# Graph attention layer on one core: batched norm statistics, norms one step later, merged halves and a bias on the tensor engine in the node stage

## Chip, cores and metric

One Trainium2 chip, one of its cores. The metric is the device time of one execution in microseconds (us). Engines are called as in the profile: PE (TensorE), DVE (VectorE), ACT (ScalarE), POOL (GpSimd), SP (SyncE, which only issues transfers here).

## What is computed

A graph attention layer with 6250 nodes of 512 features, 8 heads of 64, and 106,250 edges sorted by destination (the arrays that the layer is called with; the sizes that stand inside the reference are not used):

```python
q, k, v = (h @ Wq), (h @ Wk), (h @ Wv)            # each reshaped to (n, H, DK)
e = einsum('ehd,ehd->eh', k[src], q[dst]) / sqrt(DK)
m = segment_max(e, dst); ex = exp(e - m[dst]); z = segment_sum(ex, dst)
a = segment_sum((ex / z[dst])[:, :, None] * v[src], dst).reshape(n, DM)
x1 = layernorm(h + a @ Wo, ln1_g, ln1_b)
f  = relu(x1 @ W1 + b1) @ W2 + b2                 # 512 -> 256 -> 512
L  = layernorm(x1 + f, ln2_g, ln2_b)
out = layernorm(x + L)                            # h is x; this last norm has no gain and no bias
```

## The kernel before

Everything is float32. The projections q, k, v are made first; then the edge stage takes 840 tiles of 128 edges and writes partial sums per run of equal destinations to memory (`parts`: 512 sums, 8 denominators z, 8 maxima m a row, W = 528); a short carry stage joins the runs that cross tile borders (`firsts`). The last stage, the node stage, is the one that changes.

It has 49 tiles of 128 nodes (NT = 49, the last overlaps the one before it). All five engines run their own instruction stream, joined by semaphores, and each does one `step(s)` for s = 0 to NT - 1 + FINISH. In step s an engine works on several tiles at once, each at another phase of its way: tile s - 1 is merged (MERGE), tile s - 2 goes through the attention projection (ATTEND), and so on. Before, the phases are

```python
MERGE, ATTEND, NORM1, FEED, NORM2, NORM3, FINISH = 1, 2, 3, 4, 5, 6, 7
```

so there are 56 steps. Steps 0 to 7 and 48 to 55 are written out, steps 8 to 47 run in a hardware loop of four steps a turn (`loop5`). The order within a step is fixed by the order in the code, one queue an engine:

- POOL: `fetch(s)` first: it waits until DVE has made `attn` of tile s - 2, copies three row numbers (L1471), and issues two indirect gathers, `pa` from `parts` (L1475) and `pb` from `firsts` (L1487). Then `inverse_root` for the first norm of tile s - 3 and for the second norm of tile s - 5: each is a `pow` of one number a partition (L1494) and a multiply (L1497). Then gain and bias of the first norm (L1512, L1515), the gain of the second norm (L1519), and `inverse_root` for the third norm.
- ACT: the exponential for the merge (L1598), the PSUM evacuations of the transposed x1 and attn (L1580), the norm of the output (L1588, then stored by SP), the first norm once `rooted[0]` has come from POOL, the relu, the second norm.
- PE: transposes of x1 and of attn (L1531), x1 @ W1 (L1553), attn @ Wo (L1561), hidden @ W2 (L1568).
- DVE: for each norm an add that makes its input (L1644), `bn_stats` (L1649), `bn_aggr` (L1657) and two one-element operations, negated mean and variance plus epsilon (L1663, L1665). Among them, the merge of tile s - 1: joint maximum (L1678), two differences (L1686, L1688), two products for z (L1708, L1710), their sum, a floor of 1e-30 and the reciprocal (L1722, L1728, L1734), the weights (L1739), `pa` and `pb` times the weights (L1750, L1752), their sum `attn` (L1757). Also `x_two` plus the second norm's bias h2 (L1700), and `x1b` = x1 plus b2 (L1746), which is what the second residual adds.

The only order between engines is that of the semaphores; there is no planner.

Of the kernel before, what the change touches and what calls it, by code (L numbers as in the profile page):

```python
# [5 lines left out]
DK = DM // H  # L6
P = 128
# [35 lines left out]
def build(nc, x, src, dst, Wq, Wk, Wv, Wo, ln1_g, ln1_b, ln2_g, ln2_b, W1, b1, W2, b2, out):  # L43
# [4 lines left out]
    with ExitStack() as ctx:  # L48
# [1178 lines left out]
        vec = {n: sb(f"{n}_sb", [P, DM]) for n in ("g1", "h1", "g2", "h2", "b2")}  # L1227
        with ExitStack() as st:
            w5_in = sem("w5_in")
# [25 lines left out]
            with nc.Block() as block:  # L1255
                @block.sync
                def _(sp):
# [8 lines left out]
                    for n, a in (("g1", ln1_g), ("h1", ln1_b), ("g2", ln2_g), ("h2", ln2_b), ("b2", b2)):  # L1266
                        sp.dma_start(vec[n][:, :], a.unsqueeze(0).to_broadcast([P, DM])).then_inc(w5_in, 16)
                    sp.wait_ge(w5_in, 9 * 16)
# [5 lines left out]
                def _(g):  # L1274
# [5 lines left out]
                                          base=DK - 1, pattern=[[-1, DM]], channel_multiplier=DK))  # L1280

# [33 lines left out]
                @block.scalar  # L1315
                def _(act):
                    act.wait_ge(diff_ready, 2)
                    act.activation(keep[:, :], keep[:, :], ACT.Exp).then_inc(exp_ready, 1)
                    act.activation(take[:, :], take[:, :], ACT.Exp).then_inc(exp_ready, 1)
# [50 lines left out]
        with ExitStack() as st:  # L1370
            half_neg = sb("half_neg", [P, 1], f32, st)
            ring = lambda n, name, shape, dt=f32: [sb(f"{name}{i}", shape, dt, st) for i in range(n)]
            rows5 = ring(2, "rows5_", [P, 3], i32)
            pa, pb = ring(2, "pa", [P, W]), ring(2, "pb", [P, W])
            x_one, x_two = ring(2, "x_one", [P, DM]), ring(2, "x_two", [P, DM])
            top_m = ring(2, "top_m", [P, H])
            diff, wgt, zz = ring(2, "diff", [P, 2, H]), ring(2, "wgt", [P, 2, H]), ring(2, "zz", [P, 2, H])
            attn = ring(2, "attn", [P, DM])
            aT, x1T, hT = ring(2, "aT", [P, 4, P]), ring(2, "x1T", [P, 4, P]), ring(2, "hT", [P, 2, P])
            r1 = ring(2, "r1", [P, DM])  # L1380
            x1 = ring(2, "x1_", [P, DM])
            x1b = ring(4, "x1b", [P, DM])
# [5 lines left out]
            mv = [ring(2, f"mv{i}_", [P, 2]) for i in range(3)]  # L1388
            rstd = [ring(2, f"rstd{i}_", [P, 2]) for i in range(3)]
# [5 lines left out]
            added, moments, powered, rooted, normed = (  # L1395
                [sem(f"{n}{i}") for i in range(3)] for n in ("added", "moments", "powered", "rooted", "normed"))
            x1_ready, x1b_ready, y2_ready = sem("x1_ready"), sem("x1b_ready"), sem("y2_ready")
            x1_turned, x1T_ready = sem("x1_turned"), sem("x1T_ready")
            h_done, hT_ready, f_done = sem("h_done"), sem("hT_ready"), sem("f_done")
            pconst = sem("pconst")  # L1400
            rows_copied, gained, d5_turn = sem("rows_copied"), sem("gained"), sem("d5_turn")
            topped, shifted, sum_step = sem("topped"), sem("shifted"), sem("sum_step")
# [4 lines left out]
            MERGE, ATTEND, NORM1, FEED, NORM2, NORM3, FINISH = 1, 2, 3, 4, 5, 6, 7  # L1407
# [3 lines left out]
            def loop5(eng, one):  # L1411

                for s in range(2 * RING5):
                    one(s, s % RING5)
                with eng.Fori(2 * RING5, NT - RING5, RING5) as s:
# [5 lines left out]
            assert (NT - 1) % RING5 == 0  # L1421

# [13 lines left out]
            with nc.Block() as block:  # L1436
                @block.sync
                def _(sp):
                    def step(s, k):
# [5 lines left out]
                        t, q = s - NORM2, (k - NORM2) % 2  # L1445
# [15 lines left out]
                def _(g):  # L1461
                    g.memset(half_neg[:, :], -0.5).then_inc(pconst, 1)
                    topa, topb, topm = g.to_reg(NULL_A), g.to_reg(NULL_B), g.to_reg(NULL_MORE - 1)
                    most = g.value_load(most_runs[P - 1:P, 0:1])
                    g.wait_ge(pconst, 1)

                    def fetch(t, q):
# [7 lines left out]
                        g.indirect_dma_start(out=pa[q][:, :], out_offset=None, in_=parts[:, :],  # L1475
# [3 lines left out]
                        with g.If(most >= FEW):  # L1479
                            g.wait_ge(a_in[q], seen(t, q))  # L1480
                            g.sem_inc(go5, 1)
                            g.indirect_dma_start(out=pa[q][:, :], out_offset=None, in_=more_parts[:, :],
# [4 lines left out]
                        g.indirect_dma_start(out=pb[q][:, :], out_offset=None, in_=firsts[:, :],  # L1487
                                             in_offset=bass.IndirectOffsetOnAxis(ap=rows5[q][:, 1:2], axis=0),
                                             bounds_check=topb, oob_is_err=False).then_inc(b_in[q], 16)

                    def inverse_root(i, t, q):

                        g.wait_ge(moments[i], 2 * t + 2)
                        g.tensor_tensor(out=rstd[i][q][:, 0:1], in0=mv[i][q][:, 1:2], in1=half_neg[:, :],  # L1494
                                        op=ALU.pow).then_inc(powered[i], 1)
                        g.wait_ge(powered[i], t + 1)
                        g.tensor_tensor(out=rstd[i][q][:, 1:2], in0=mv[i][q][:, 0:1], in1=rstd[i][q][:, 0:1],  # L1497
                                        op=ALU.mult).then_inc(rooted[i], 1)

                    def step(s, k):  # L1500
                        if on(s):
                            fetch(s, k % 2)
                        t1, q1 = s - NORM1, (k - NORM1) % 2
                        t2, q2 = s - NORM2, (k - NORM2) % 2
                        t3, q3 = s - NORM3, (k - NORM3) % 2
                        if on(t1):
                            inverse_root(0, t1, q1)
                        if on(t2):
                            inverse_root(1, t2, q2)
                        if on(t1):  # L1510
                            g.wait_ge(normed[0], t1 + 1)
                            g.tensor_tensor(out=x1[q1][:, :], in0=x1[q1][:, :], in1=vec["g1"][:, :],  # L1512
                                            op=ALU.mult).then_inc(gained, 1)
                            g.wait_ge(gained, t1 + 1)
                            g.tensor_tensor(out=x1[q1][:, :], in0=x1[q1][:, :], in1=vec["h1"][:, :],  # L1515
# [5 lines left out]
                        if on(t3):  # L1521
                            inverse_root(2, t3, q3)
# [4 lines left out]
                def _(pe):  # L1527
# [6 lines left out]
                    def step(s, k):  # L1534
                        tf, qf = s - FEED, (k - FEED) % 2
                        ta, qa = s - ATTEND, (k - ATTEND) % 2
                        if on(tf):
# [3 lines left out]
                            turn(x1[qf], 1, x1_turned)  # L1541
# [21 lines left out]
                        if on(tf):  # L1563
# [3 lines left out]
                            for f in range(2):  # L1567
                                last = pe.matmul(bank[5 + qf][:, :], hT[qf][:, f, :], w2_sb[:, f, :], start=f == 0, stop=f == 1)  # L1568
# [5 lines left out]
                def _(act):  # L1574
# [8 lines left out]
                    def norm(i, t, q, a, o, free, n):  # L1583

                        act.wait_ge(rooted[i], t + 1)
# [201 lines left out]
```

## Time and profile before

| what | value |
|---|---|
| time, median of 3 runs | 2914.06 us (2911.03 to 2916.51) |
| profiled execution, first to last instruction | 2900.8 us |
| lies around the span (median less span) | 13.3 us |
| node stage, from the first POOL operation (2334.7) to the end | 566 us |
| of it steps 8 to 47, the loop (2400.58 to 2840.16) | 439.6 us, 10.99 us a step |
| granted TensorE clock in the loop | 1.00 of full |

The profiled execution gives only its span; its time is taken as the span plus those 13.3 us. In the trace a row of a timeline has the start in us from the span's start, the duration in us, the engine, the line, the operation, what it writes and reads, and in square brackets the idle time before it with what ended it. A row's duration includes the time that the operation stood waiting inside its engine after it was issued, so the same operation can show different durations. Start to start of two neighbours in a busy stretch is what an operation costs its engine.

### The profile page before, as it was taken

How to read it: one execution, taken by the hardware profiler on the slowest of the kernel's cores; microseconds unless marked ns; L12 is line 12 of the kernel's file. 1: busy time of each engine (PE TensorE's matmuls, PEld its weight loads, DVE VectorE, ACT ScalarE, POOL GpSimd, SP SyncE). 2: the span in 40 equal slices, each digit the busy share in tenths (PEclk: the TensorE clock that was granted, in tenths of full speed). 3: DMA queues.
4: the chain of work that ended last, by engine and by line, in shares of the span. 5: the costliest groups of instructions: out<-in, count | busy, mean ns of one | idle time of the engine just before them, and what ended most of it. 6: DMA issues, size and time to landing. Idle time of an engine off the chain costs nothing. (4 is left out here: it accounts for less than half of the span.)

```text
span 2900.8 us, 44997 instructions
## 1 busy us (share of the span) xinstructions
PE 2475.7 (85%) x9333; PEld 1524.7 (53%) x9333; DVE 2474.3 (85%) x4881; ACT 1535.6 (53%) x4794; POOL 1951.6 (67%) x2132
## 2 busy tenths in 40 slices
PE   4999997888988899898898898898999557877776
PEld 2888885444555555555555555555555334444443
DVE  7997775898998898899999998988988469898987
ACT  1222222666766677667667676676677013333333
POOL 2111112887888888888888888888886058888886
PEclk9999998899999999999999999999999579999998
DMA  5333333888888888888888888888886243333332
GB/s 144 126 135 125 132 129 133 296 281 272 283 279 277 279 277 282 277 283 280 282 276 283 283 283 280 276 287 283 285 270 215 75 114 124 128 110 128 114 124 81
DMA packets 221821, 623.12 MB, mean 215 GB/s; under 512 B 31048, under 2 KB 47605, under 8 KB 221693
## 3 DMA queue, kind: packets, MB, share of 16 engines
q0 software_dynamic: 138768, 484.59, 50.3%
q1 hardware_dynamic: 82925, 137.36, 13.9%
q14 instruction: 113, 0.93, 0.1%
q8 instruction: 15, 0.25, 0.0%
HBM read 549.16 MB, written 85.79 MB: 219 GB/s over the span
## 5 line engine op out<-in xcount | busy, mean ns | idle before, releaser
L940 POOL DMA_INDIRECT kv<-kv_rows,idx x840 | 945.0, 1125 | 218.3 <-issue 200.6
L1093 PE MATMUL bank<-wv,pick 128*128 128x512 f32 x1680 | 936.0, 643 | 2.6 <-POOL wv L948 2.6
L1003 ACT ACTIVATE wv<-kv,zm 128x64 f32<-128x64 f32 x3360 | 833.7, 336 | 10.9
L1129 DVE TENSOR_TENSOR prod<-kv,bank 128x512 f32<-128x512 f32 x840 | 570.2, 679 | 137.2 <-PE bank L1066 89.6
L1141 DVE TENSOR_REDUCE score<-prod 128x8 f32<-128x512 f32 x840 | 565.4, 673 | 22.8 <-issue 22.8
L1095 PEld LDWEIGHTS bank<-zm,pick 128*128 128x128 f32 x1680 | 334.9, 199 | 435.4 <-issue 435.4
L1064 PE MATMUL bank<-q_g,expand 128*128 128x512 f32 x840 | 420.6, 501 | 80.5 <-DVE q_g L1134 56.2
L982 ACT ACTIVATE away<-bank,minus_p 128x512 bf16<-128x512 f32 x210 | 142.8, 680 | 500.2 <-PE bank L1053 500.2
L948 POOL TENSOR_TENSOR wv<-kv,zm 128x512 f32<-128x512 f32 x315 | 338.5, 1075 | 18.7 <-ACT zm L1024 10.9
L1066 PE MATMUL bank<-q_g,expand 128*128 128x512 f32 x840 | 348.1, 414 | 0.0
L1093 PEld LDWEIGHTS bank<-wv,pick 128*128 128x128 f32 x1680 | 299.9, 199 | 83.6 <-issue 27.4
L526 POOL DMA_INDIRECT row_of<-starts_rows,tile_i x49 | 49.0, 1001 | 395.0 <-DVE tile_f L455 395.0
L1095 PE MATMUL bank<-zm,pick 128*128 128x16 f32 x1680 | 252.4, 226 | 0.0
L1064 PEld LDWEIGHTS bank<-q_g,expand 128*128 128x128 f32 x840 | 167.4, 199 | 133.1 <-issue 92.7
L1561 PE MATMUL bank<-wo_sb,aT 128*128 128x512 f32 x392 | 179.0, 600 | 2.6 <-ACT aT L1580 2.6
L1066 PEld LDWEIGHTS bank<-q_g,expand 128*128 128x128 f32 x840 | 169.9, 202 | 4.9
L931 POOL DMA_INDIRECT q_f<-q_rows,q_idx x105 | 108.1, 1029 | 86.0 <-POOL idx L928 81.9
L1568 PE MATMUL bank<-w_sb,hT 128*128 128x512 f32 x196 | 98.0, 623 | 61.1 <-ACT hT L1617 61.1
L986 ACT ACTIVATE expand<-away 128x512 fp32r<-128x512 bf16 x210 | 132.6, 631 | 22.5
L1175 DVE TENSOR_TENSOR pick<-iota_row,runs_g 128x1024 f32<-128x1024 f32 x105 | 143.8, 1370 | 0.0
L1134 DVE TENSOR_TENSOR q_g<-q_f,q_g 128x512 fp32r<-128x512 f32 x105 | 129.0, 1229 | 16.9 <-ACT q_g L993 16.9
L1183 DVE TENSOR_TENSOR wv<-kv,zm 128x512 f32<-128x512 f32 x105 | 132.7, 1263 | 3.0 <-PE bank L1093 2.8
(222 smaller groups left out, 3800.4 us busy)
## 6 DMA issues: line engine op xcount, KB each, us to landing
parts<-part_sb SPq DMA_DIRECT2D x105, 264.0 KB, 5.4
kv_rows<-kv_out SPq DMA_DIRECT2D x49, 512.0 KB, 2.9
kv<-kv_rows,idx POOLq DMA_INDIRECT x840, 5.7
xt<-in_x_dram SPq DMA_DIRECT2D x49, 256.0 KB, 3.2
q_rows<-q_out SPq DMA_DIRECT2D x49, 256.0 KB, 2.0
x_one<-in_x_dram SPq DMA_DIRECT2D x49, 256.0 KB, 2.8
x_two<-in_x_dram SPq DMA_DIRECT2D x49, 256.0 KB, 3.8
out_dram<-o_sb SPq DMA_DIRECT2D x49, 256.0 KB, 2.1
```

Source lines behind the costliest of these rows:

```text
L940: g.indirect_dma_start(out=kv[a.slot][:, j, :], out_offset=None, in_=kv_rows[:, :], in_offset=bass.IndirectOffsetOnAxis(ap=idx[a.slot][:, ...
L948: g.tensor_tensor(out=heads(wv[j][:, :]), in0=heads(kv[b.slot][:, j, DM:2 * DM]), in1=zm[b.slot][:, j, 0:H].unsqueeze(2).to_broadcast([P, ...
L982: act.activation(away[h][:, :], KEY[:, :], ACT.Abs, bias=minus_p[:, 0:1]).then_inc(away_ready, 1)
L1003: last = act.activation(wv[j][:, cols], kv[b.slot][:, j, DM + h * DK:DM + (h + 1) * DK], ACT.Copy, scale=zm[b.slot][:, j, h:h + 1])
L1064: pe.matmul(EXPANDED[j % 2][:, :], expand[c.slot][h][:, m * P:(m + 1) * P], q_g[c.slot][:, 0:DM], start=True, stop=False)
L1066: pe.matmul(EXPANDED[j % 2][:, :], expand[c.slot][h][:, m * P:(m + 1) * P], q_g[c.slot][:, DM:2 * DM], start=False, stop=True).then_inc(ex ...
L1093: pe.matmul(SUMS[b.half][:, :], pick[b.slot][:, j, :], wv[j][:, :], start=j == 0, stop=j == GT - 1).then_inc(sums_done, 1)
L1095: pe.matmul(SMALL[b.half][:, 0:2 * H], pick[b.slot][:, j, :], zm[b.slot][:, j, :], start=j == 0, stop=j == GT - 1).then_inc(zsum_done, 1)
L1129: v.tensor_tensor(out=prod[(c.slot * GT + j) % 3][:, :], in0=kv[c.slot][:, j, 0:DM], in1=EXPANDED[j % 2][:, :], op=ALU.mult).then_inc(prod ...
L1141: v.tensor_reduce(out=score[c.slot][:, j, :], in_=heads(prod[(c.slot * GT + j) % 3][:, :]), axis=AX.X, op=ALU.add).then_inc(score_done, 1)
L1175: v.tensor_tensor(out=pick[b.slot][:, :, :], in0=iota_row[:, :].unsqueeze(1).to_broadcast([P, GT, P]), in1=runs_g[b.slot][:, :, 0:1].to_br ...
L1561: last = pe.matmul(bank[2 + qa][:, :], aT[qa][:, c, :], wo_sb[:, c, :], start=c == 0, stop=c == 3)
```

## The change

1. The `inverse_root` pairs (three `pow`, three multiplies on POOL a step) are replaced by one `pow` on three columns a partition, at the end of POOL's step, after one DVE add of epsilon on three columns (`var3`). Mean times root, negated, is one DVE operation at the head of the next DVE step (`off3`, which increments `rooted`). The six one-element DVE operations go. The roots of the norms whose input was made in step s - 1 are thus used by ACT in step s: the phases become `MERGE, ATTEND, ADD1, NORM1, FEED, ADD2, NORM2, ADD3, FINISH = 1..9`, the number of steps 58, the written-out head 12 steps, the loop 36.
2. `x_two` + h2 moves from DVE to POOL, between the two operations on x1.
3. `x1b` = x1 + b2 goes; b2 is added in PSUM by two matmuls more, a row of ones against a float32r pair (high part, rest) of b2. The pair is made in the carry stage by ACT and POOL. x1 gets four buffers.
4. `pa` and `pb` become the halves of one tile `pab`, so that the two differences, the two products for z, and the two 512-wide scalings (now 1024 wide) are one DVE operation each; floor and sum of z become one.
5. ACT's order becomes: x1T and aT evacuations, first norm, exponential, second norm, relu, third norm.

```diff
-            MERGE, ATTEND, NORM1, FEED, NORM2, NORM3, FINISH = 1, 2, 3, 4, 5, 6, 7
+            MERGE, ATTEND, ADD1, NORM1, FEED, ADD2, NORM2, ADD3, FINISH = 1, 2, 3, 4, 5, 6, 7, 8, 9
+            MEASURES = NT - 1 + ADD3 - ADD1 + 1
...
-                for s in range(2 * RING5):
+                for s in range(3 * RING5):
...
# POOL, after fetch(s, k % 2)
-                        if on(t1):
-                            inverse_root(0, t1, q1)
-                        if on(t2):
-                            inverse_root(1, t2, q2)
                         if on(t1):
+                            x1_t = x1[(k - NORM1) % 4]
                             g.wait_ge(normed[0], t1 + 1)
+                            g.tensor_tensor(out=x1_t[:, :], in0=x1_t[:, :], in1=vec["g1"][:, :],
+                                            op=ALU.mult).then_inc(gained, 1)
+                        if on(t2):
+                            g.wait_ge(two_in[q2], seen(t2, q2))
+                            g.tensor_tensor(out=x_two[q2][:, :], in0=x_two[q2][:, :], in1=vec["h2"][:, :],
+                                            op=ALU.add).then_inc(x2_ready, 1)
+                        if on(t1):
                             g.wait_ge(gained, t1 + 1)
...
-                        if on(t3):
-                            inverse_root(2, t3, q3)
+                        n, r = s - ADD1, (k - ADD1) % 2
+                        if measuring(n):
+                            g.wait_ge(shifted, n + 1)
+                            if from_tile(n, 2):
+                                for i, stage in enumerate((NORM1, NORM2, FINISH)):
+                                    if on(s - 1 - stage):
+                                        g.wait_ge(normed[i], s - stage)
+                            g.tensor_tensor(out=rstd3[r][:, :], in0=var3[r][:, :], in1=half_neg[:, :],
+                                            op=ALU.pow).then_inc(powered, 1)
# PE
-                                last = pe.matmul(bank[5 + qf][:, :], hT[qf][:, f, :], w2_sb[:, f, :], start=f == 0, stop=f == 1)
+                                pe.matmul(bank[5 + qf][:, :], hT[qf][:, f, :], w2_sb[:, f, :], start=f == 0, stop=False)
+                            for f in range(2):
+                                last = pe.matmul(bank[5 + qf][:, :], ones_r[:, :], b2_pair[:, f, :], start=False, stop=f == 1)
# DVE, at the head of a step
+                        if measuring(n - 1):
+                            v.wait_ge(powered, n)
+                            v.scalar_tensor_tensor(out=off3[1 - r][:, :], in0=mv3[1 - r][:, :, 0], scalar=-1.0,
+                                                   in1=rstd3[1 - r][:, :], op0=ALU.mult, op1=ALU.mult).then_inc(rooted, 1)
# DVE, the rest of a step after the change, in order
+  add(0) top_m measure(0) diff join(0) add(1) measure(1) add(2) join(1) z_parts measure(2) z_sum join(2)
+                        if measuring(n):
+                            ...
+                            v.tensor_scalar(out=var3[r][:, :], in0=mv3[r][:, :, 1], scalar1=EPS, scalar2=None,
+                                            op0=ALU.add).then_inc(shifted, 1)
+  reciprocal, weights (w)
-                            v.tensor_tensor(out=heads(a[:, 0:DM]), in0=heads(a[:, 0:DM]), in1=wide(w[:, 0, :]),
+                            v.tensor_tensor(out=ab[:, :, 0:DM].rearrange("p a (h d) -> p a h d", h=H),
+                                            in0=ab[:, :, 0:DM].rearrange("p a (h d) -> p a h d", h=H),
+                                            in1=w[:, :, :].unsqueeze(3).to_broadcast([P, 2, H, DK]),
                                             op=ALU.mult).then_inc(scaled, 1)
-                            v.tensor_tensor(out=heads(b[:, 0:DM]), in0=heads(b[:, 0:DM]), in1=wide(w[:, 1, :]),
-                                            op=ALU.mult).then_inc(scaled, 1)
...
+                            v.tensor_tensor(out=attn[qm][:, :], in0=ab[:, 0, 0:DM], in1=ab[:, 1, 0:DM],
                                             op=ALU.add).then_inc(attn_ready, 1)
```

## Rows read from the trace of the kernel before

**Rows 1.** POOL's first copy, the loop's first, and the first after the loop

```profile
2335.31 0.18 POOL L1471 COPY rows<-node_rows 128x3 int32<-128x3 int32 x1 [0.48 <-POOL half_neg L1462]
...
2400.58 0.59 POOL L1471 COPY rows<-node_rows 128x3 int32 x1 [0.16 <-issue]
...
2840.16 0.18 POOL L1471 COPY rows<-node_rows 128x3 int32<-128x3 int32 x1
```

**Rows 2.** Busy time of the engines in the loop of the node stage

```profile
core 0: us, PE busy (x) PEld busy (x) DVE busy (x) ACT busy (x) POOL busy (x), PEclk, DMA share, GB/s
2400.40:2840.00 439.60, 344.77 (x1448) 192.79 (x1449) 391.59 (x1166) 165.03 (x322) 375.01 (x481) 1.00 0.36 121
```

**Rows 3.** POOL's timeline, one step of the loop and the next copy

```profile
2653.55 0.18 POOL L1471 COPY rows<-node_rows 128x3 int32 x1
2654.57 1.11 POOL L1475 DMA_INDIRECT pa<-parts,rows  x1 [0.83 <-POOL rows L1471]
2655.98 0.99 POOL L1487 DMA_INDIRECT pb<-firsts,rows  x1 [0.30 <-issue]
2657.00 0.74 POOL L1494 TENSOR_TENSOR rstd<-mv,half_neg 128x1 f32<-128x1 f32 x1
2657.96 1.08 POOL L1494 TENSOR_TENSOR rstd<-mv,half_neg 128x1 f32<-128x1 f32 x1
2659.26 1.26 POOL L1512 TENSOR_TENSOR x<-x,g_sb 128x512 f32<-128x512 f32 x1
2660.60 1.26 POOL L1515 TENSOR_TENSOR x<-x,h_sb 128x512 f32<-128x512 f32 x1
2661.82 1.27 POOL L1519 TENSOR_TENSOR y<-y,g_sb 128x512 f32<-128x512 f32 x1
2663.05 0.56 POOL L1494 TENSOR_TENSOR rstd<-mv,half_neg 128x1 f32<-128x1 f32 x1
...
2664.18 0.44 POOL L1471 COPY rows<-node_rows 128x3 int32 x1 [0.31 <-issue]
```

**Rows 4.** Waits in the loop: who, for whom, total us, times, longest

```profile
ACT x L1588 <- POOL rstd L1497: 139.5, 36, 4.6
DVE top_m L1678 <- DMA pb<-firsts,rows: 41.8, 38, 2.0
```

**Rows 5.** DVE's timeline around the same step

```profile
2657.23 0.68 DVE L1752 TENSOR_TENSOR pb<-pb,wgt 128x512 f32<-128x512 f32 x1
2657.94 0.69 DVE L1757 TENSOR_TENSOR attn<-pa,pb 128x512 f32<-128x512 f32 x1
2658.56 0.69 DVE L1644 TENSOR_TENSOR r<-x_one,bank 128x512 f32<-128x512 f32 x1
2661.10 0.78 DVE L1678 TENSOR_TENSOR top_m<-pa,pb 128x8 f32<-128x8 f32 x1 [1.85 <-DMA pb<-firsts,rows]
2661.81 0.68 DVE L1649 BATCH_NORM_STATS2 stats<-r 128x6 f32<-128x512 f32 x1
2662.41 0.70 DVE L1686 TENSOR_TENSOR diff<-pa,top_m 128x8 f32<-128x8 f32 x1
```

**Rows 6.** DVE's timeline after the loop

```profile
2855.72 1.75 DVE L1750 TENSOR_TENSOR pa<-pa,wgt 128x512 f32<-128x512 f32 x1
2857.39 1.75 DVE L1752 TENSOR_TENSOR pb<-pb,wgt 128x512 f32<-128x512 f32 x1
...
2865.45 0.18 DVE L1657 BATCH_NORM_AGGREGATE mv<-stats 128x2 f32<-128x6 f32 x1 [0.19 <-DVE stats L1649]
2865.66 0.15 DVE L1663 TENSOR_SCALAR mv<-mv 128x1 f32<-128x1 f32 x1
```

**Rows 7.** POOL's timeline at the same time

```profile
2855.24 1.68 POOL L1515 TENSOR_TENSOR x<-x,h_sb 128x512 f32<-128x512 f32 x1
2856.88 1.71 POOL L1519 TENSOR_TENSOR y<-y,g_sb 128x512 f32<-128x512 f32 x1
2858.55 0.99 POOL L1494 TENSOR_TENSOR rstd<-mv,half_neg 128x1 f32<-128x1 f32 x1
```

**Rows 8.** DVE in the edge stage, a 1024-wide operation with repeated operands

```profile
2237.03 1.22 DVE L1175 TENSOR_TENSOR pick<-iota_row,runs_g 128x1024 f32<-128x1024 f32 x1
```

**Rows 9.** PE in the edge stage, float32r matmuls of 512 columns back to back

```profile
1514.72 0.40 PE L1066 MATMUL bank<-q_g,expand 128*128 128x512 f32 x1
1514.96 0.40 PE L1064 MATMUL bank<-q_g,expand 128*128 128x512 f32 x1
```

**Rows 10.** POOL's timeline, step 3 in the head and two steps after the loop

```profile
2355.77 0.58 POOL L1494 TENSOR_TENSOR rstd<-mv,half_neg 128x1 f32<-128x1 f32 x1 [2.52 <-DVE mv L1665]
...
2357.55 1.59 POOL L1512 TENSOR_TENSOR x<-x,g_sb 128x512 f32<-128x512 f32 x1 [0.93 <-ACT x L1588]
...
2865.50 1.27 POOL L1512 TENSOR_TENSOR x<-x,g_sb 128x512 f32<-128x512 f32 x1
...
2872.96 1.26 POOL L1512 TENSOR_TENSOR x<-x,g_sb 128x512 f32<-128x512 f32 x1
```

More of the change, by code:

```diff
@@ L1377, in build @@
             diff, wgt, zz = ring(2, "diff", [P, 2, H]), ring(2, "wgt", [P, 2, H]), ring(2, "zz", [P, 2, H])
+            z_sum = ring(2, "z_sum", [P, H])
             attn = ring(2, "attn", [P, DM])
@@ L1387, in build @@
             stats = [ring(2, f"stats{i}", [P, 6]) for i in range(3)]
-            mv = [ring(2, f"mv{i}_", [P, 2]) for i in range(3)]
-            rstd = [ring(2, f"rstd{i}_", [P, 2]) for i in range(3)]
+            mv3, var3, rstd3, off3 = (
+                ring(2, "mv3_", [P, 3, 2]), ring(2, "var3_", [P, 3]), ring(2, "rstd3_", [P, 3]), ring(2, "off3_", [P, 3]))
+            half_neg = sb("half_neg", [P, 3], f32, st)
             go5 = sem("go5")
@@ L1421, in build, with measuring @@
             assert (NT - 1) % RING5 == 0
+            def measuring(n):
+                return not isinstance(n, int) or 0 <= n < MEASURES
             def on(t):
@@ L1718, in step @@
                         if on(t2):
-                            moment(1)
+                            join(1)
                         if on(tm):
-                            v.wait_ge(sum_step, tm * 5 + 2)
-                            v.tensor_tensor(out=z[:, 0, :], in0=z[:, 0, :], in1=z[:, 1, :],
-                                            op=ALU.add).then_inc(sum_step, 1)
+                            v.wait_ge(exp5, tm + 1)
+                            v.tensor_tensor(out=z[:, :, :], in0=ab[:, :, DM:DM + H], in1=w[:, :, :],
+                                            op=ALU.mult).then_inc(z_parts, 1)
                         if on(t3):
@@ L1726, in step @@
                         if on(tm):
-                            v.wait_ge(sum_step, tm * 5 + 3)
-                            v.tensor_scalar(out=z[:, 0, :], in0=z[:, 0, :], scalar1=1e-30, scalar2=None,
-                                            op0=ALU.max).then_inc(sum_step, 1)
+                            v.wait_ge(z_parts, tm + 1)
+                            v.scalar_tensor_tensor(out=z_sum[qm][:, :], in0=z[:, 0, :], scalar=1e-30, in1=z[:, 1, :],
+                                                   op0=ALU.max, op1=ALU.add).then_inc(z_summed, 1)
@@ L1734, in step @@
-                            v.reciprocal(z[:, 1, :], z[:, 0, :]).then_inc(sum_step, 1)
-                        if on(t3):
-                            moment(2)
+                            v.wait_ge(z_summed, tm + 1)
+                            v.reciprocal(z_sum[qm][:, :], z_sum[qm][:, :]).then_inc(z_inverted, 1)
                         if on(tm):
-                            v.wait_ge(sum_step, tm * 5 + 5)
-                            v.tensor_tensor(out=w[:, :, :], in0=w[:, :, :], in1=z[:, 1:2, :].to_broadcast([P, 2, H]),
+                            v.wait_ge(z_inverted, tm + 1)
@@ L1740, in step @@
+                            v.tensor_tensor(out=w[:, :, :], in0=w[:, :, :],
+                                            in1=z_sum[qm][:, :].unsqueeze(1).to_broadcast([P, 2, H]),
                                             op=ALU.mult).then_inc(weighted, 1)
-                        t, q = s - NORM1, (k - NORM1) % 2
-                        if on(t - 1):
-                            v.wait_ge(x1_ready, t)
-                            if from_tile(t - 1, 4):
-                                v.wait_ge(added[1], t - 4)
-                            v.tensor_tensor(out=x1b[(k - NORM1 - 1) % 4][:, :], in0=x1[1 - q][:, :], in1=vec["b2"][:, :],
-                                            op=ALU.add).then_inc(x1b_ready, 1)
@@ L1758, in step @@
                                             op=ALU.add).then_inc(attn_ready, 1)
+                    for r in range(2):
+                        v.memset(mv3[r][:, :, :], 1.0).then_inc(mv_set, 1)
+                    v.wait_ge(mv_set, 2)
                     loop5(v, step)
```

168 lines of the change are left out of this document (74 added, 94 removed).

## The prediction, made before the changed kernel was run

> **What bounds the kernel now.** Only the node stage changes in earnest, so I read its loop first. Steps 8 to 47 run from POOL's copy at 2400.58 to the one at 2840.16 [rows 1]: 439.6 us for 40 steps, 10.99 us a step. The busy time by stage [rows 2] gives, per step, DVE 391.59 / 40 = 9.79 us, POOL 9.38, PE 8.62, ACT 4.13. By these shares DVE looks like the bound; it isn't. POOL's timeline [rows 3] has no idle time but the 0.83 and 0.30 us that belong to issuing the two gathers and 0.31 us at the turn of the loop, while DVE waits 41.8 us in the loop for gathers that POOL issued, and ACT waits 139.5 us for POOL's roots [rows 4]. POOL's queue sets the pace. Its step in [rows 3], from start to start:
>
> - fetch, 2653.55 to 2657.00: 3.45 us
> - the roots and multiplies of two norms, 2657.00 to 2659.26: 2.26 us
> - three 512-wide operations, 2659.26 to 2663.05: 3.79 us, which is 1.34 for the one whose successor needs its result and 1.22 for the others
> - the third root and the loop's turn, to 2664.18: 1.13 us
>
> That is 10.63 us; other steps are longer where a `pow` or a copy stands behind DVE (the `pow` at 2657.96 shows 1.08 us, the one at 2663.05 only 0.56), which makes the mean 10.99.
>
> **How POOL and DVE hold each other up.** This decides the case. `top_m` on DVE is 8 numbers wide, yet takes 0.78 us from 2661.10 and ends at 2661.88; POOL's L1515 ended at 2661.86 [rows 3, 5]. `diff`, also 8 wide, takes 0.70 us and ends at 2663.11, when L1519 ends (2663.09). Between them `bn_stats`, with one input, runs at its usual 0.68, and at 2658.56 the add that reads PSUM takes 0.69. So a DVE operation with both inputs in SBUF waits until POOL's running 1.2 us operation is over. After the loop two wide ones meet [rows 6, 7]: POOL L1515 until 2856.92; DVE's scaling of `pa`, issued 2855.72, ends only at 2857.47; POOL L1519, issued 2856.88, shows 1.71 instead of 1.26; DVE's second scaling again 1.75; then `pow` 0.99 instead of 0.56. They alternate, the one that waits longest goes first, and each runs at full length: the times add. Before, this cost little, because DVE's wide two-input operations fell mostly into POOL's fetch and roots (`pb` and `attn` at 2657.23 and 2657.94 [rows 5]).
>
> The Trainium skill, page "SBUF — State Buffer", section "Who interferes with whom", has the same as a rule, for any width: a DVE instruction with two SBUF inputs contends with a GpSimd instruction that reads SBUF, and the loser blocks for the whole of it. It speaks against part 2 of the change; the trace agrees for 8 and 512 elements, and no row shows the new 1024-wide scaling against POOL. By the rule the sum below stands; without it, it would be rival 1's.
>
> **The change, part by part.**
>
> POOL loses 2.26 + about 0.82 us of roots (1.13 less the loop's 0.31) and gains one 512-wide add (1.22) and one `pow` of three columns. A one-column `pow` costs 0.63 start to start when undisturbed (0.56 recorded). No row shows three columns. Bounds: 0.63 if its cost is per instruction, three times that, 1.9, if all is per column. A copy of three numbers takes no longer than a multiply of one (0.18), so I take 0.8. POOL's own work is then 3.45 + 4.95 (four wide operations, one 0.07 longer) + 0.8 + 0.1 (a quarter of the loop's turn) = 9.3, with small delays 9.6.
>
> DVE loses the add to `x_two` and `x1b` (0.61 each), four of its eight small merge operations, and the six one-element ones for two new ones, at about 0.07 each. The scaling becomes one operation of 1.21 [rows 8]. Its step without any waiting: `off3` 0.1, add 0.6, `top_m` 0.1, stats 0.6, `diff` and join 0.2, add 0.6, stats 0.7, add 0.6, join 0.1, `z_parts` 0.1, stats 0.6, `z_sum` and join 0.2, `var3`, reciprocal and weights 0.5 (a small operation that needs its neighbour's result starts 0.21 after it [rows 6]), scaling 1.3, `attn` 0.7: 7.0 us, against 9.8.
>
> PE gains two float32r matmuls of 512 columns, 0.24 us each by start to start [rows 9], so 9.1 of a longer step. Even at twice that price it has almost 1 us left. ACT has the same work, 4.1 us. Dropping one broadcast load and making the pair of b2 lie in the carry stage, ahead of the long chain of DVE and PE; I cost them at nothing, and the third buffer pair of x1 too. If that cover were gone, it would be 1 or 2 us once.
>
> What is new is the order. `off3` at the head of DVE's step s waits for the `pow` at the end of POOL's step s - 1. And POOL's fetch at the head of step s + 1 waits for `attn`, the last operation of DVE's step s. Before, DVE was half a step ahead of that: the `attn` that ends at 2658.63 [rows 5] is the one that the fetch at 2664.18 [rows 3] waits for, 5.5 us later. Now a whole DVE step must fit between a `pow` and the next fetch, side by side with POOL's own step, and its tail (weights, scaling, `attn`) meets four wide POOL operations in a row. Behind a waiting fetch stands all of POOL's queue. Counting from the start of POOL's copy:
>
> - 0 to 3.44: POOL fetches. DVE does `off3`, adds and stats through `add(2)`, until 3.48; join. The first norm is done by ACT at about 1.1.
> - POOL's wide operations: 3.44, 4.66, 5.88, 7.10 to 8.32.
> - `z_parts` (two inputs) comes at 3.58, waits until 4.66. Stats until 5.35. `z_sum` waits until 5.88. Join, `var3` (6.3), reciprocal. The weights wait until 7.10 and slip in, 0.07.
> - The scaling needs the weights and so is just too late: POOL's last wide operation holds it off until 8.4. It runs until 9.6. `pow` stands behind it and runs until about 10.2, beside `attn`, which starts 0.1 after the scaling and ends at 10.4.
> - Fetch again, after 0.05, and 0.1 for the loop.
>
> Sum: 3.45 + 4.95 + 1.21 + 0.8 + 0.15 = **10.56 us a step**, 0.43 less than before; over the same 40 steps -17 us. Most of POOL's 1.4 us of saved time is given back to the shared access.
>
> **Head and tail.** Before, steps 0 to 7 take 65.3 us [rows 1]. In step 3 POOL waited 2.52 us for DVE's moments and 0.93 for ACT's norm [rows 10]; with norms a step later such waits lie behind the fetch, and the first full step is step 7, not 5. Going through the steps I get 58 us: -7. The tail has two more steps. A step without a fetch is 7.46 us before [rows 10], and the last ones, with one norm alone, are shorter; two of 4 to 7.5 us each, less what the others save, gives +8 (bounds +2 and +15). Together +1.
>
> Sum against the profiled execution: 2900.8 - 17 + 1 = 2885, and with the 13.3 us around the span 2898. The median of the runs shown is that same span with those 13.3 us, so the forecast is **2898 us**.
>
> **Rivals.**
>
> 1. POOL's queue alone sets the pace; DVE's tail fits in. Then a step is 9.6 us, -56 us in 40 steps, 2859 us. For it: POOL is the bound now, and it is relieved of most. Against: the ends that coincide in [rows 3, 5] and the doubled durations in [rows 6, 7], and that no gap for 1.9 us of DVE's tail is left beside four POOL operations. 0.12.
> 2. All in a row, with a cheap `pow`: the weights come one POOL operation earlier, the scaling goes ahead of the last wide POOL operation, and `pow` stands behind `attn`. 3.45 + 4.95 + 1.21 + 0.7 + 0.63 = 10.94: no change, 2906 to 2919 us. For it: it takes only 0.2 us less on DVE. 0.17.
> 3. Slower: the three-column `pow`. In my order 0.85 us of it are hidden beside `attn`; above that it lengthens each step, and in rival 2's order all of it does. With 1.3 us a step is 11.0 in the one and 11.6 in the other order, 2916 to 2942 us, 2928 in the middle. It decides from about 1.3 us in my order, 0.85 in the other. Against: the copy of three numbers. 0.22, with PE or a late gather as another cause counted in.
> 4. The forecast, 2886 to 2908 us: 0.49.
>
> A change under 0.2% (5.8 us) is about what a measurement of this kernel can't tell from none. Faster: all of 1 and 4 and a little of 2, 0.63; within: most of 2, 0.15; slower: 0.22. The range for 8 in 10 leaves half of rival 1 and the far end of rival 3 out: 2866 to 2926.
>
> **What would show it.** In the loop of the changed kernel: a step of 10.5 to 10.6 us between POOL's copies; the copy waiting for `attn`, 0.5 to 1 us a step, where it never waited in the loop before; the 1024-wide scaling at 2 us or more instead of 1.21, ending where a POOL operation's end lets it; `z_parts` and `z_sum` stretched to about 1 and 0.6 us; the `pow` at 1 us or more because it stood behind the scaling; PE at about 9.1 us a step, DVE no longer waiting for gathers. ACT's first norm no longer waits in front of the relu. The forecast is wrong if scaling and `attn` show 1.29 and 0.69 beside POOL's wide operations (rival 1), if the undelayed `pow` is over 1.3 us (rival 3), or if the copies are spaced as before (rival 2).

## The result and the profile after

| what | before | after |
|---|---|---|
| median | 2912.55 us of 4 runs (2910.11 to 2916.51) | 2985.41 us of 4 runs (2984.62 to 2987.29) |
| profiled execution, span | 2900.8 us | 2982.9 us |
| head, first to 9th copy | 65.3 us | 59.3 us |
| 40 steps from the 9th copy on | 439.6 us, 10.99 a step | 505.6 us, 12.64 a step |
| tail, from the 49th copy to the end | 60.6 us | 73.6 us |

The changed kernel is slower: ratio 1.0233, interval 1.0173 to 1.0294. Forecast were 2898 us and a range of 2866 to 2926. By the table the node stage is 73 us longer (head -6, loop +66, tail +13). The spans differ by 9 us more, which lie ahead of the node stage, mostly in the edge stage. The change doesn't touch that stage, and POOL's copy of the row numbers for its last eight tiles stands anywhere from 2206.5 to 2216.9 us in the twelve profiled executions of this document. Of the 51 executions of the kernel before beside the experiments below, 15 took 2943 to 2949 us and the others 2899 to 2920, so the ratios given there, which count some of the longer ones, can be up to 0.8% too low.

POOL's copies at both ends of the same 40 steps (timeline of after; answers to [rows 1]), and the engines' busy time between them ([rows 2]):

```profile
2403.70 0.18 POOL L1488 COPY rows<-node_rows 128x3 int32<-128x3 int32 x1 [0.15 <-DVE attn L1749]
...
2909.32 0.18 POOL L1488 COPY rows<-node_rows 128x3 int32<-128x3 int32 x1 [1.52 <-DVE attn L1749]
```

```profile
2403.70:2909.32 505.62, 398.74 (x1524) 244.02 (x1523) 487.12 (x762) 159.24 (x320) 324.47 (x320) 0.90 0.35 105
```

DVE is busy for 487 of 506 us with 762 instructions, where before it took 392 for 1166. Fewer instructions, more busy time: some of them must be waiting inside. POOL on the other hand dropped to 8.1 us of a 12.6 us step. One step of POOL's timeline (answers to [rows 3]):

```profile
2657.05 0.18 POOL L1488 COPY rows<-node_rows 128x3 int32 x1 [1.59 <-DVE attn L1749]
2658.10 1.12 POOL L1492 DMA_INDIRECT pab<-parts,rows  x1 [0.86 <-POOL rows L1488]
2659.52 1.00 POOL L1504 DMA_INDIRECT pab<-firsts,rows  x1 [0.31 <-issue]
2660.55 1.27 POOL L1516 TENSOR_TENSOR x<-x,g_sb 128x512 f32<-128x512 f32 x1
2661.77 1.27 POOL L1520 TENSOR_TENSOR x_two<-x_two,h_sb 128x512 f32<-128x512 f32 x1
2663.00 1.26 POOL L1524 TENSOR_TENSOR x<-x,h_sb 128x512 f32<-128x512 f32 x1
2664.22 1.25 POOL L1528 TENSOR_TENSOR y<-y,g_sb 128x512 f32<-128x512 f32 x1
2667.74 0.88 POOL L1537 TENSOR_TENSOR rstd<-var,half_neg 128x3 f32<-128x3 f32 x1 [2.27 <-DVE var L1729]
2669.99 0.18 POOL L1488 COPY rows<-node_rows 128x3 int32 x1 [1.37 <-DVE attn L1749]
```

And DVE's, of this step and of the one before (answers to [rows 5]):

```profile
2647.58 0.67 DVE L1663 TENSOR_TENSOR z<-x_two,y 128x512 f32<-128x512 f32 x1
...
2648.26 5.00 DVE L1715 TENSOR_TENSOR zz<-pab,wgt 128x16 f32<-128x16 f32 x1
...
2660.04 5.99 DVE L1663 TENSOR_TENSOR z<-x_two,y 128x512 f32<-128x512 f32 x1
2665.95 0.17 DVE L1674 BATCH_NORM_AGGREGATE mv<-stats 128x2 f32<-128x6 f32 x1
2666.05 0.14 DVE L1715 TENSOR_TENSOR zz<-pab,wgt 128x16 f32<-128x16 f32 x1
2666.11 0.68 DVE L1668 BATCH_NORM_STATS2 stats<-z 128x6 f32<-128x512 f32 x1
2666.71 0.14 DVE L1721 SCALAR_TENSOR_TENSOR z_sum<-zz 128x8 f32<-128x8 f32 x1
...
2667.78 1.23 DVE L1741 TENSOR_TENSOR pab<-pab,wgt 128x1024 f32<-128x1024 f32 x1
2669.05 0.69 DVE L1749 TENSOR_TENSOR attn<-pab 128x512 f32<-128x512 f32 x1
```

The add `z`, 0.67 us when free, takes 5.99: it ends 0.56 us after POOL's fourth wide operation (2665.47). It passed the three borders between POOL's operations and got in at none. In the step before, `z` got through and the 16-wide `zz` (0.14 us when free) waited 5.00 us for its whole row in its place. It goes on like this through the loop: of the 40 steps 24 have a late `z` and are 12.9 us long, 16 have a late `zz` and are 12.2 long. What depends on it then follows alone: `var3`, `pow` (2.27 us late), the scaling undisturbed at 1.23, `attn`, and the fetch that waits for it. The waits, over the loop (who, for whom, total us, times, longest; answers to [rows 4]):

```profile
POOL rstd L1537 <- DVE var L1729: 72.7, 40, 2.3
...
POOL rows L1488 <- DVE attn L1749: 59.9, 40, 1.6
```

So POOL idles 3.3 us a step, and a step is a chain: fetch 3.45, four wide operations 4.92, then from the row's end to the scaling 2.3 (1.65 where `zz` was the late one), scaling 1.27, and 0.94 from `attn` to the next copy: 12.9 and 12.2 us.

### The profile page after: what moved, and what is told of

Its sections match the earlier page's. It is cut to its first block and busy times, and to the rows that moved or that the text cites. A ratio compares the mean times of both kernels' runs of the same rounds, so it can differ in the third digit from the quotient of the medians.

```text
span 2982.9 us, 44306 instructions
## 1 busy us (share of the span) xinstructions
PE 2551.5 (86%) x9431; PEld 1590.8 (53%) x9431; DVE 2550.7 (86%) x4403; ACT 1531.1 (51%) x4796; POOL 1909.7 (64%) x1942
## 5 line engine op out<-in xcount | busy, mean ns | idle before, releaser
L1577 PE MATMUL bank<-wo_sb,aT 128*128 128x512 f32 x392 | 187.4, 622 | 2.1 <-ACT aT L1598 2.1
L1663 DVE TENSOR_TENSOR z<-x_two,y 128x512 f32<-128x512 f32 x49 | 170.5, 3480 | 0.0
L1598 ACT ACTIVATE x1T<-bank 128x512 f32<-128x512 f32 x49 | 29.3, 597 | 252.9 <-PE bank L1547 252.9
L1547 PE MATMUL bank<-ident,attn 128*128 128x128 f32 x196 | 39.2, 334 | 132.3 <-DVE attn L1749 132.3
```

The costliest lines, as they stand in the source:

```text
L1577: last = pe.matmul(bank[2 + qa][:, :], aT[qa][:, c, :], wo_sb[:, c, :], start=c == 0, stop=c == 3)
L1663: v.tensor_tensor(out=o[q][:, :], in0=in0, in1=in1, op=ALU.add).then_inc(added[i], 1)
```

## Experiments

Each was timed beside the kernel before. That kernel's median was 2911.99 us beside the four runs on pauses between the wide operations, more work, part 2 undone and another order; 2908.22 beside those on one pause inside the row and part 3 alone; 2915.7 beside the other four. Unless said otherwise the edit is to the changed kernel. A step is the mean of steps 8 to 47, from POOL's copy to POOL's copy.

**A pause between the wide operations.** Three waits on semaphores make each of POOL's wide operations wait for the end of the one before.

```diff
+                            if on(t1):
+                                g.wait_ge(gained, t1 + 1)
...
+                            if on(t2):
+                                g.wait_ge(x2_ready, t2 + 1)
...
+                            if on(t1):
+                                g.wait_ge(x1_ready, t1 + 1)
```

> The changed kernel; on POOL each of the four wide operations of a step waits for the one before it to be complete, so that there is a pause of about 0.1 us at each of the three borders. All else is the same. Theory A (starvation: a DVE operation with two SBUF inputs that is not done when POOL starts an unbroken row of wide operations waits for the whole row, and a pause lets it in): the add of the third residual drops from 3.5 us in the mean to under 1.9, the products for z to at most 1.3, a step from 12.64 to 10.7 to 11.1 us, the time from 2985 to 2905 to 2930 us, though POOL does nothing less. Theory B (the new order: a whole DVE step with its chain of dependent operations must fit between pow and fetch; the port only adds durations): three pauses more can only cost, 12.6 to 12.9 us a step, 2985 to 3000 us. Theory C (the add waits for the data of this step's last POOL operation): the same as B.

2939.76 us, ratio 1.0065 (1.0020 to 1.0111), steps of 11.60 us. `z` now has a mean of 1.70 us (before these waits 3.91) and `zz` of 1.21 (2.08), so the row of four did hold them off. The gain, 46 us, is less than the 55 to 80 expected by theory A: the paused row takes 5.66 us in the mean instead of 4.93, and `var3`, free before, 1.18 instead of 0.17.

**More work for DVE.** Two `bn_stats` of `y` (1.2 us) more, ahead of `z`.

```diff
+                            for i in range(2):
+                                v.bn_stats(out=spare[i][:, :], in_=y[q2][:, :]).then_inc(again, 1)
```

> The changed kernel with work added: two more bn_stats of 0.6 us each on DVE, into a tile that nobody reads, ahead of the add of the third residual. Theory A: that add now arrives about 0.5 us after POOL's row of wide operations has begun instead of 0.5 to 0.7 us before, and gets in after its first operation; a step falls from 12.64 to 11.1 to 11.7 us and the time to 2925 to 2950 us, although DVE does 1.2 us more a step. Theory B: 1.2 us more a step, 13.8 us, 3030 us. Theory C: unchanged, since DVE waits anyway, 2985 us.

2995.59 us, ratio 1.0238 (1.0144 to 1.0333), steps of 12.91 us: only 0.27 of 1.2 us shows, and that because `z` is now the late one in all 40 steps. So DVE's own work isn't what makes the step long. No theory's number came: theory A, too, was wrong in that `z`, once it comes after the row's start, would get in behind the first operation. It now comes 0.5 to 0.7 us after that start, and still stays until the row is over (2665.53 + 0.55):

```profile
2660.59 1.27 POOL L1517 TENSOR_TENSOR x<-x,g_sb 128x512 f32<-128x512 f32 x1
...
2664.26 1.27 POOL L1529 TENSOR_TENSOR y<-y,g_sb 128x512 f32<-128x512 f32 x1
```

```profile
2661.26 4.82 DVE L1664 TENSOR_TENSOR z<-x_two,y 128x512 f32<-128x512 f32 x1
```

**Part 2 undone.** The add of h2 to `x_two` goes back from POOL to DVE, ahead of `bn_stats` of `y`.

```diff
-                            g.tensor_tensor(out=x_two[q2][:, :], in0=x_two[q2][:, :], in1=vec["h2"][:, :],
+                            v.tensor_tensor(out=x_two[q3][:, :], in0=x_two[q3][:, :], in1=vec["h2"][:, :],
```

> The changed kernel with the add of x_two and h2 back on DVE (ahead of the second bn_stats); POOL has three wide operations, with the pause for the result of the first after it, as before the change. Theory A: the pause lets DVE in, 10.5 to 11.0 us a step, 2900 to 2925 us. Theory B: DVE's chain is 0.6 us longer and POOL's row 1.2 us shorter and not the cause, 12.6 to 13.2 us, 2985 to 3010 us. Theory C: POOL's row is 1.2 us shorter, 11.6 to 12.0 us, 2940 to 2960 us.

2906.42 us, ratio 0.9981 (0.9948 to 1.0013), steps of 10.84 us, as theory A expected. The four other parts together are worth nothing that can be told from no change; part 2 on top of them costs 79 us. POOL's row has three operations left, and the second waits for the result of the first. `z` comes in there, after 2.21 us.

**Part 2 alone.** The kernel before, with the add on POOL right behind the fetch.

```diff
+                            g.tensor_tensor(out=x_two[q3][:, :], in0=x_two[q3][:, :], in1=vec["h2"][:, :],
+                                            op=ALU.add).then_inc(shifted, 1)
```

> The kernel before with part 2 alone: the add of x_two and h2 moved from DVE to POOL, there after the fetch and ahead of the roots. POOL sets the pace of the kernel before, so by its queue: 10.99 + 1.22 = 12.2 us a step, 48 to 60 us more in all, 2960 to 2972 us. If DVE were what counts, its step falls by 0.6 us: 2890 us.

2987.24 us, ratio 1.0238 (1.0173 to 1.0303), steps of 12.73 us, more than expected. Of the 1.74 us more a step 1.22 is what one more wide operation costs POOL's queue; the rest isn't split up further. One wide operation behind the gather's issue already takes 1.8 us from an 8-wide product, here the second of the two; the weights and both scalings then take turns with the wide operations, as in [rows 6, 7]:

```profile
2652.99 1.00 POOL L1487 DMA_INDIRECT pb<-firsts,rows  x1 [0.30 <-issue]
2654.01 1.27 POOL L1508 TENSOR_TENSOR x_two<-x_two,h_sb 128x512 f32<-128x512 f32 x1
```

```profile
2653.28 0.15 DVE L1708 TENSOR_TENSOR zz<-pa,wgt 128x8 f32<-128x8 f32 x1
2653.35 1.97 DVE L1710 TENSOR_TENSOR zz<-pb,wgt 128x8 f32<-128x8 f32 x1
...
2658.88 1.75 DVE L1750 TENSOR_TENSOR pa<-pa,wgt 128x512 f32<-128x512 f32 x1
2660.55 1.75 DVE L1752 TENSOR_TENSOR pb<-pb,wgt 128x512 f32<-128x512 f32 x1
```

**One pause ahead of the row.** The trace of the changed kernel has such a pause once, by itself. In step 7, before the loop, POOL's row stands behind an idle 0.57 us, and DVE gets in at its borders:

```profile
2396.78 1.27 POOL L1516 TENSOR_TENSOR x<-x,g_sb 128x512 f32<-128x512 f32 x1 [0.57 <-ACT x L1605]
```

```profile
2396.83 1.25 DVE L1715 TENSOR_TENSOR zz<-pab,wgt 128x16 f32<-128x16 f32 x1 [0.76 <-ACT wgt L1626]
2398.12 1.18 DVE L1721 SCALAR_TENSOR_TENSOR z_sum<-zz 128x8 f32<-128x8 f32 x1
```

The experiment makes one in every step. A one-column multiply on POOL between the gather's issue and the row, for whose end the first wide operation waits. The four wide operations are untouched.

```diff
+                            g.tensor_tensor(out=tick[:, :], in0=half_neg[:, 0:1], in1=half_neg[:, 1:2],
+                                            op=ALU.mult).then_inc(ticked, 1)
+                            g.wait_ge(ticked, t1 + 1)
```

> The changed kernel with a one-column multiply on POOL between the second gather's issue and the row of four wide operations; the first wide one waits until that multiply is complete, so there is a pause of 0.1 us ahead of the row, and none inside it. So far: after the loop and in step 7, where POOL had been idle ahead of the row, DVE got in between its operations; in the loop, where the row follows the gather's issue directly, it did not, whether it came before the row or 0.7 us into it. Theory D1 (a pause right ahead of the row is enough) and D2 (what counts is which instruction stands directly ahead, the gather's issue or another): DVE gets in at the borders, a step 10.9 to 11.6 us, 2915 to 2945 us. Theory D3 (only a pause at the border itself opens it): DVE waits for the whole row as before, 12.6 to 12.9 us, 2980 to 3000 us.

2911.31 us, ratio 0.9962 (0.9919 to 1.0006), steps of 10.86 us, a little under what D1 and D2 expected: an instruction more a step gives 74 us back. The row still runs with 1.22 us from start to start, but DVE gets in at each of its borders:

```profile
2659.88 0.48 POOL L1518 TENSOR_TENSOR tick<-half_neg 128x1 f32<-128x1 f32 x1
2660.44 1.27 POOL L1522 TENSOR_TENSOR x<-x,g_sb 128x512 f32<-128x512 f32 x1
2661.66 1.27 POOL L1526 TENSOR_TENSOR x_two<-x_two,h_sb 128x512 f32<-128x512 f32 x1
2662.88 1.27 POOL L1530 TENSOR_TENSOR x<-x,h_sb 128x512 f32<-128x512 f32 x1
2664.10 1.27 POOL L1534 TENSOR_TENSOR y<-y,g_sb 128x512 f32<-128x512 f32 x1
2665.33 1.87 POOL L1543 TENSOR_TENSOR rstd<-var,half_neg 128x3 f32<-128x3 f32 x1
```

```profile
2659.64 0.68 DVE L1669 TENSOR_TENSOR z<-x_two,y 128x512 f32<-128x512 f32 x1
...
2660.98 0.75 DVE L1727 SCALAR_TENSOR_TENSOR z_sum<-zz 128x8 f32<-128x8 f32 x1
...
2661.96 0.99 DVE L1735 TENSOR_SCALAR var<-mv 128x3 f32<-128x3 f32 x1
...
2663.09 1.09 DVE L1742 TENSOR_TENSOR wgt<-wgt,z_sum 128x16 f32<-128x16 f32 x1
2664.21 2.24 DVE L1747 TENSOR_TENSOR pab<-pab,wgt 128x1024 f32<-128x1024 f32 x1
2666.49 0.69 DVE L1755 TENSOR_TENSOR attn<-pab 128x512 f32<-128x512 f32 x1
```

**The same without the wait.** Only the last line of that diff is left out.

> As the kernel with the pause ahead, but the first wide operation doesn't wait for the small multiply, so no pause. D2 (the instruction directly ahead): 10.9 to 11.6 us a step, 2915 to 2945 us, as with the pause. D1 (a pause) and D3: unchanged, 12.6 to 12.9 us, 2980 to 3000 us.

2962.65 us, ratio 1.0162 (1.0095 to 1.0228), steps between 11.5 and 13.1 us, 12.15 in the mean. That lies between the two ranges expected. In each of the 40 steps one operation of DVE still stands until the row's end, as by D1 and D3: `z` in 9 (13.1 us), `zz` in 13 (12.4) and only `z_sum` in 18 (11.5). POOL's row starts 0.15 us later behind the multiply, and in those 18 steps `z` and `zz` are done before it. `z_sum`, which comes 0.49 us after the row's start (0.54 in the run above), takes 4.47 us here and 0.75 there. It is the wait, not the extra instruction, that opens the borders behind it. It changes what happens ahead of the row, too: without it `z` issued 0.51 us ahead of the multiply (2592.99) stood for the whole row, 6.14 us; with it `z` issued 0.24 us ahead of the multiply was free.

```profile
2619.10 1.27 POOL L1521 TENSOR_TENSOR x<-x,g_sb 128x512 f32<-128x512 f32 x1
```

```profile
2619.59 4.47 DVE L1726 SCALAR_TENSOR_TENSOR z_sum<-zz 128x8 f32<-128x8 f32 x1
```

**One pause inside the row.** POOL's add to `x_two` is put behind the bias of x1, which waits for the end of the first wide operation; the other three run on.

```diff
+                        if on(t1):
+                            g.wait_ge(gained, t1 + 1)
+                            g.tensor_tensor(out=x1_t[:, :], in0=x1_t[:, :], in1=vec["h1"][:, :],
+                                            op=ALU.add).then_inc(x1_ready, 1)
                         if on(t2):
...
-                        if on(t1):
-                            g.wait_ge(gained, t1 + 1)
-                            g.tensor_tensor(out=x1_t[:, :], in0=x1_t[:, :], in1=vec["h1"][:, :],
-                                            op=ALU.add).then_inc(x1_ready, 1)
```

> The changed kernel with the x_two add put behind the first wide operation of POOL's row, so that it has to wait there once (for the evacuation that it reads), and the three that follow run on without a pause. D1 (a pause opens the borders that come after it, too): VectorE's additions and products get in at the later borders, steps of 10.9 to 11.6 us, total 2915 to 2945. Otherwise (a pause opens only its own border): VectorE gets in once behind the first wide operation and what comes next starves behind the remaining three, steps of 11.5 to 12.5 us, total 2945 to 2985.

2920.02 us, ratio 1.0053 (1.0033 to 1.0073), steps of 11.21 us, as the first of the two expected. After the pause the later borders are open, too: with POOL's operations at 2648.24, 49.59, 50.81 and 52.03, DVE's operations with two inputs show

```profile
2648.22 1.34 DVE L1715 TENSOR_TENSOR zz<-pab,wgt 128x16 f32<-128x16 f32 x1
...
2650.08 0.80 DVE L1721 SCALAR_TENSOR_TENSOR z_sum<-zz 128x8 f32<-128x8 f32 x1
...
2652.25 1.10 DVE L1736 TENSOR_TENSOR wgt<-wgt,z_sum 128x16 f32<-128x16 f32 x1
```

**Part 3 alone.** The kernel before, with b2 in PSUM and `x1b` gone.

```diff
+                            for f in range(2):
+                                last = pe.matmul(bank[5 + qf][:, :], ones_r[:, :], b2_pair[:, f, :], start=False, stop=f == 1)
...
-                            add(1, x1b[(k - NORM2) % 4][:, :], bank[5 + q2][:, :])
+                            add(1, x1[(k - NORM2) % 4][:, :], bank[5 + q2][:, :])
```

> The kernel before with part 3 alone: the second bias goes onto TensorE as two more matmuls on each of the two slices, and the x1b add on VectorE is gone. If POOL's 10.99 us a step set the pace of the loop of before, as the prediction says, the copies stay 10.9 to 11.0 us apart and the time is within 0.2% of before. If TensorE were the bound, two pairs of 0.24 us matmuls would show as 0.5 us a step (+24 us); if VectorE's work were, the missing add would show as a gain of about 20 us.

2901.9 us, ratio 0.9965 (0.9932 to 0.9998), steps of 10.88 us. That is 4 us less in the loop, about the 0.2% expected, and far from +24 or -20. This agrees with POOL's queue as what set the pace of the kernel before, and two more matmuls a step cost nothing that shows there.

**Another order on DVE.** What has two inputs in SBUF (`off3`, `zz`, `z`, `z_sum`, weights, scaling, `attn`) goes to the head of DVE's step, beside POOL's fetch; the adds that read PSUM, the statistics and `var3` come behind, beside the row; then `top_m` and `diff` of the next tile, whose exponential ends ACT's step.

```diff
-                            add(0, x_one[q1][:, :], bank[2 + q1][:, :])
...
-                            measure(0)
...
-                            add(1, x1[(k - ADD2) % 4][:, :], bank[5 + q2][:, :])
...
                             add(2, x_two[q3][:, :], y2[q3][:, :])
...
+                            add(0, x_one[q1][:, :], bank[2 + q1][:, :])
+                            measure(0)
...
+                            add(1, x1[(k - ADD2) % 4][:, :], bank[5 + q2][:, :])
...
+                            v.wait_ge(a_in[qn], seen(s, qn))
```

> The changed kernel with DVE's step in another order, the same operations: after off3 come products for z, add of the third residual, sum, reciprocal, weights, scaling and attn, which all have two SBUF inputs, in the 3.4 us of POOL's fetch; then the adds that read PSUM, the three bn_stats, the joins and var3 beside POOL's wide operations; joint maximum and differences of the next tile at the end, beside pow. ACT's exponential goes to the end of its step. Theory A: nothing of DVE meets POOL's row, a step is POOL's own queue or PE, 9.5 to 9.9 us, 2855 to 2875 us. Theory B: a DVE step still lies between two pows, 7 us of work in 9.6, so the same as A if dependence alone counts, but if the order of loads and fetch is what costs, no gain over before, 2912 us or more. It is above all the test whether both kernels can be beaten.

2858.19 us, ratio 0.9750 (0.9661 to 0.9838), steps of 9.60 us, as theory A expected. The five parts are unchanged, only the order on two queues moved. `z`, `zz`, `z_sum` and the scaling show 0.69, 0.17, 0.16 and 1.23 us, as when free, and POOL waits for nothing but its own fetch (1.15 us a step) and, 3.1 us in all, `var3`. The edit does two things, though: it also takes `top_m`, `diff` and the exponential one step ahead, out of the way from `pow` to `attn`. No run separates the two.

**That order, and `x_two` back on DVE,** at the end of its step; the exponential goes right behind the evacuation of x1T.

```diff
+                            v.tensor_tensor(out=x_two[qx][:, :], in0=x_two[qx][:, :], in1=vec["h2"][:, :],
+                                            op=ALU.add).then_inc(x2_ready, 1)
```

> The kernel in the other order with two changes: the add of x_two and h2 back on DVE, for the next step's tile and at the end of the step, where DVE waited 0.7 us for pow; and ACT's exponential directly after the evacuation of x1T, so that this no longer waits behind it (PE waited 0.9 us a step for x1T). POOL's queue falls from 9.6 to 8.4 us; PE, 8.55 us busy, and DVE, about 8.5, are next: 9.0 to 9.3 us a step, 2833 to 2850 us. If the order of the other kernel (9.60 us) was held by something else than POOL's queue, no change, 2858 us.

2839.94 us, ratio 0.9727 (0.9665 to 0.9790), steps of 9.25 us, as expected, and the fastest of all. Over 300 us in the loop PE is now at 96%, the highest of the engines:

```profile
2450.00:2750.00 300.00, 287.78 (x1243) 167.34 (x1243) 264.78 (x650) 129.20 (x263) 244.03 (x227) 1.00 0.47 142
```

## Why the prediction was wrong

- **The step that failed** is the one on how POOL and DVE hold each other up: "They alternate, the one that waits longest goes first". I had read that in [rows 6, 7], where two wide queues meet, and in [rows 3, 5]; in both, POOL's L1515 had waited for the result of the operation ahead of it, and L1519 stands behind that pause. In the change the four stand directly behind a gather's issue, without a pause, and there DVE doesn't get in between them. The timeline of the prediction had `z` done at 3.48, as the row begins, and let `z_parts` (`zz` in the trace) in at the first border and `z_sum` at the second. In 24 of the 40 steps `z` stood for the row, in the other 16 `z_parts` did, and `z_sum` came only behind the row. 10.56 us forecast, 12.64 measured: 2.1 us a step.
- With the pause ahead of the row the end of the timeline holds almost as it was written: scaling 2.24, `pow` 1.87, `z_sum` 0.75 (forecast "2 us or more", "1 us or more", "about 0.6"), `attn` after it, copies 10.86 apart. In that the row starts 3.85 us after the copy instead of 3.48, so without the multiply and its wait a step would be about 10.5, an estimate from these two means. Two small things differ: `z_parts` is free (0.17, forecast about 1), and the weights stand 1.09 (forecast 0.07). So the 2.1 us over the forecast come from this one premise.
- **Its sizes** were right: the `pow` of three columns 0.88 us recorded (0.8 taken), the scaling 1.23 (1.21), wide operations 1.22 apart, head -6 (-7). The tail's +13 is inside its bounds of +2 to +15, above the +8 taken. Part 3 was free.
- **The time around the span** was wrong. The profiled execution of after took 2984.62 us with a span of 2982.9: 1.7 us, not 13.3. The execution of before with its span of 2900.8 us was thus one of about 2902.5, 10 us under its median. The forecast would be the same without it: the sum's -16 us off the median of the runs shown, 2914.06, is 2898.
- **The rivals.** None named a row that holds its access. The slower one had the wrong mechanism (`pow`) and too small a price (2942 us at most). Rival 1, 9.6 us a step, is what the other order on DVE reached: it was POOL's own work, once no DVE operation with two SBUF inputs had to pass the row.
- The Trainium skill, page "SBUF — State Buffer", section "Who interferes with whom", says that two SBUF inputs on DVE contend with a GpSimd instruction that reads SBUF, that the shared pair of ports is an exclusive lock, and that "Issue order, not op shape, decides who blocks". The first half agrees with every run here. By the issue order, `z` at 2660.04 should have gone ahead of the wide operation at 2660.55, as far as recorded starts tell that order; the trace has no other record of it. And a lock for one instruction would have cost `zz` at most 1.27 us, not 5.00. The measurement decides: here it was lost for a row of instructions.
- What makes the pause work stays open. The runs show that a wait ahead of the row, or inside it, opens the borders that follow, and that a small instruction without one doesn't. They don't show who grants the access, nor why.

## What to carry to other kernels

When work moves to GpSimd, look at what it stands behind: several operations in a row right after an indirect DMA's issue can hold off a DVE operation with two SBUF inputs for the length of the row, however narrow it is. Put DVE's operations with two inputs beside the fetches, and the adds that read PSUM and `bn_stats` beside the row; where that can't be, a tiny instruction and a wait for it ahead of the row were worth their 0.4 us a step here. And read a rule of arbitration at a place of the trace that has the same neighbours as the new code; one meeting with another history isn't evidence for it.

## What the hardware showed that was not expected

- A row of GpSimd operations of 1.2 us each held a 16-wide DVE operation for 5.00 us and an add for 5.99 (0.14 and 0.67 when free), across three borders.
- Where a wide operation follows the gather's issue directly, it holds DVE off from 0.70 us before its own recorded start. In the loop of the changed kernel `z` issued 0.71 us or more ahead takes 0.67 us (and so is done as the row begins), and from 0.66 down it takes the row; at 0.70 both occur. With part 2 alone an 8-wide product of 0.15 us is free at 0.70 to 0.74 ahead and takes 1.9 to 2.0 us at 0.58 to 0.67, though it would have been over long before the start. With the multiply and the wait between, `z` issued 0.24 us ahead of the multiply was free, and POOL's multiply was the one that was stretched (0.48 instead of 0.20).
- It isn't only operations with two inputs: `var3`, a `TENSOR_SCALAR` of 128x3 from one input, is 0.17 us when free and 0.99 beside the wide operations with the pause ahead of the row (1.42 in the mean in the order that gave 2858 us).
- PE's granted clock in the loop fell from 1.00 to 0.90 of full, so that part of the time was spent at 1.2 instead of 2.4 GHz, between the same copies as above: PE was busy for 399 of 506 us and waited for `attn`. No wait of DVE or POOL for PE shows in the loop, so the lower clock isn't what made the steps long.
